# Experts' rows in tiles of two sizes, one ScalarE table set for Ln and Exp, and roundings without clamps

## What was changed

The sorted list gets eight tiles of 256 rows and then seven of 128 (2,944 rows in place of 3,840): an expert's rows fill whole tiles of 256 first, and the remainder goes into tiles of 128. If the tiles of 256 run out, the rest goes into tiles of 128. VectorE's sums for the places become longer. The tiles' loops are written out on all engines, with constants where registers held the index. ScalarE loads one set by hand that holds Ln and Exp where it loaded that of Ln before, ahead of the layer norms of the causal attention. Roundings whose result is within the bounds already lose their clamps, which takes one of two VectorE passes away in each place (activations of both quantised stages, attention output, weights of the cross attention, the hidden rows of the feed-forward). In the feed-forward a rounding now waits for the sum into x of the tile two earlier.

```diff
-ET = 2 * NT * P // SLOTS + NE - 1
+PAIRS = NT
+SINGLES = NE - 1
+ET = PAIRS + SINGLES
+SIZES = [SLOTS] * PAIRS + [P] * SINGLES
+STARTS = [sum(SIZES[:j]) for j in range(ET)]
+ROWS = sum(SIZES)
...
+            def rows_of(tensor, j):
+                return tensor[STARTS[j]:STARTS[j] + SIZES[j], :].rearrange("(b p) d -> p b d", p=P)
+
+            def rows_in(j):
+                sp.dma_start(xg[:, j % 2, 0:SIZES[j] // P], rows_of(xs, j)).then_inc(sem(f"xg{j % 2}_loaded"), 16)
+
+            def rows_out(j):
+                sp.wait_ge(sem("y_ready"), j + 3)
+                sp.dma_start(rows_of(ys, j), yb[:, j % 2, 0:SIZES[j] // P]).then_inc(sem(f"y{j % 2}_stored"), 16)
...
+            def hidden(layer, j):
+
+                n, u = SIZES[j], j % 2
+                e = act.value_load(eid[0:1, j:j + 1], min_val=0, max_val=NE - 1)
                 nc.scalar.copy(be[:, layer - 1, u, :], bT[:, bass.ds(e * FC + 32 * (layer - 1), FC)]).then_inc(sem("bias_ready"), 1)
-                act.wait_ge(sem("bias_ready"), i * 4 + (2 * u + layer))
+                act.wait_ge(sem("bias_ready"), 2 * j + layer)
                 for p in range(2):
-                    n = i * 4 + (2 * u + p)
-                    act.wait_ge(sem(f"l{layer}_psum"), n + 1)
-
-                    act.wait_ge(sem("h2_lo" if layer == 1 else "h1_lo"), n + 1)
+                    act.wait_ge(sem(f"l{layer}_psum"), 2 * j + p + 1)
+
+                    act.wait_ge(sem("h2_lo" if layer == 1 else "h1_lo"), 2 * j + p + 1)
                     for k in range(2):
-                        last = nc.scalar.activation(hf[:, p, SLOTS * k:SLOTS * k + SLOTS], bank[2 * (layer - 1) + p][:, SLOTS * k:SLOTS * k + SLOTS],
+                        last = nc.scalar.activation(hf[:, p, n * k:n * k + n], bank[2 * (layer - 1) + p][:, n * k:n * k + n],
                                                     ACT.Gelu, bias=be[:, layer - 1, u, 2 * p + k:2 * p + k + 1])
                     last.then_inc(sem(f"h{layer}_f32"), 1)
 
-            def expert_out(i, u):
-                act.wait_ge(sem("l3_psum"), i * 2 + (u + 1))
-                act.wait_ge(sem(f"y{u}_stored"), i * 16 + 16)
-                nc.scalar.copy(yb[:, u].rearrange("p b d -> p (b d)"), bank[4 + u][:]).then_inc(sem("y_ready"), 1)
+            def expert_out(j):
+                n, u = SIZES[j], j % 2
+                act.wait_ge(sem("l3_psum"), j + 1)
+                act.wait_ge(sem(f"y{u}_stored"), j // 2 * 16 + 16)
+                nc.scalar.copy(yb[:, u, 0:n // P].rearrange("p b d -> p (b d)"), bank[4 + u][:, 0:D * n // P]).then_inc(sem("y_ready"), 1)
 
             preload(ACT.Gelu)
-            hidden(1, 0, 0)
+            hidden(1, 0)
             act.wait_ge(sem("w_split_dve"), 6)
             nc.scalar.copy(wqb[:, :, 0].rearrange("p c h n -> p c (h n)"), wab[:].rearrange("p c h n -> p c (h n)")).then_inc(sem("wab_moved"), 1)
-            with act.Fori(0, ET // 2) as i:
-                for u in range(2):
-                    hidden(2, i, u)
-                    hidden(1, i + u, 1 - u)
-                    expert_out(i, u)
-            hidden(2, ET // 2, 0)
-            expert_out(ET // 2, 0)
-            preload(ACT.Ln)
+            for j in range(ET):
+                hidden(2, j)
+                if j + 1 < ET:
+                    hidden(1, j + 1)
+                expert_out(j)
+            nc.scalar.preload_act_table_set("natural_log_exp_and_others")
...
+            burst((nc.vector.tensor_scalar(tl[:, 0, :], pre[:, NT, :], 1.0 / SLOTS, -0.5 / SLOTS, ALU.mult, ALU.add),
+                   nc.vector.tensor_scalar(tl[:, 1, :], pre[:, NT, :], 1.0 / P, 0.5 - 0.5 / P, ALU.mult, ALU.add),
+                   nc.vector.tensor_tensor(sel[:], rank, pre[:, 0:NT, :], ALU.add)))
+            then(nc.vector.tensor_scalar(tl[:], tl[:], ROUND, None, ALU.add))
+            then(nc.vector.tensor_scalar(tl[:], tl[:], -ROUND, None, ALU.add))
+            before = cst["before"].rearrange("p (e f) -> p e f", e=NE)
+            burst(nc.vector.tensor_tensor(tri[:, w], before, tl[:, w, :].unsqueeze(1).to_broadcast([P, NE, NE]), ALU.mult) for w in range(2))
+            then(nc.vector.tensor_reduce(cum[:, :, 1:NE + 1], tri[:], AX.X, ALU.add))
+            then(nc.vector.tensor_scalar(cum[:, 0, 1:NE + 1], cum[:, 0, 1:NE + 1], float(PAIRS), float(SLOTS), ALU.min, ALU.mult))
+            burst((nc.vector.scalar_tensor_tensor(cum[:, 1, 1:NE + 1], cum[:, 0, 1:NE + 1], -2.0 / SLOTS, cum[:, 1, 1:NE + 1], ALU.mult, ALU.add),
+                   nc.vector.tensor_tensor(seg[:, 0, :], cum[:, 0, 1:NE + 1], cum[:, 0, 0:NE], ALU.subtract),
+                   nc.vector.tensor_scalar(seg[:, 1, :], cum[:, 0, 0:NE], -1.0, None, ALU.add)))
+            over_experts = lambda k: seg[:, k, :].unsqueeze(1).to_broadcast([P, NT, NE])
+            burst((nc.vector.tensor_scalar(seg[:, 2, :], cum[:, 1, 0:NE], float(P), float(PAIRS * SLOTS), ALU.mult, ALU.add),
+                   nc.vector.tensor_tensor(late[:], sel[:], over_experts(0), ALU.is_gt)))
+            then(nc.vector.tensor_tensor(seg[:, 2, :], seg[:, 2, :], cum[:, 0, 1:NE + 1], ALU.subtract))
+            burst((nc.vector.tensor_tensor(late[:], late[:], over_experts(2), ALU.mult),
+                   nc.vector.tensor_tensor(sel[:], sel[:], over_experts(1), ALU.add)))
+            then(nc.vector.tensor_tensor(sel[:], sel[:], late[:], ALU.add))
             burst(nc.vector.tensor_tensor(pick[:, r], pick[:, r], sel[:], ALU.mult) for r in range(2))
             burst(nc.vector.tensor_reduce(posf[:, r], pick[:, r], AX.X, ALU.add) for r in range(2))
-            nc.vector.tensor_copy(pos[:], posf[:]).then_inc(sem("route_ready"), 1)
-
-            then(nc.vector.tensor_tensor(eidg[:], cst["iota"].unsqueeze(2).to_broadcast([P, 16, NE - 1]),
-                                         tl[:, 1, 0:NE - 1].unsqueeze(1).to_broadcast([P, 16, NE - 1]), ALU.is_ge))
-            then(nc.vector.tensor_reduce(eidf[:], eidg[:], AX.X, ALU.add))
+            then(nc.vector.tensor_scalar(over[:], posf[:], float(ROWS), -float(ROWS - (PAIRS - 1) * SLOTS), ALU.is_ge, ALU.mult))
+            nc.vector.tensor_tensor(pos[:], posf[:], over[:], ALU.add).then_inc(sem("route_ready"), 1)
...
+            def split_hidden(layer, j):
+                n = SIZES[j]
+                h = packed((h1 if layer == 1 else h2)[:], n)
                 for p in range(2):
-                    n = i * 4 + (2 * u + p)
-                    hi = h[:, 0, 2 * p:2 * p + 2, :].rearrange("p f n -> p (f n)")
-                    dve.wait_ge(sem(f"h{layer}_f32"), n + (1 + CREDIT))
-                    nc.vector.tensor_copy(hi, hf[:, p, :]).then_inc(sem("h_hi"), 1)
-                    dve.wait_ge(sem("h_hi"), i * 8 + (4 * u + 2 * layer + p - 1))
-                    nc.vector.tensor_tensor(h[:, 1, 2 * p:2 * p + 2, :].rearrange("p f n -> p (f n)"), hf[:, p, :], hi, ALU.subtract).then_inc(sem(f"h{layer}_lo"), 1)
-
-            split_rows(0, 0)
-            split_rows(0, 1)
-            split_hidden(1, 0, 0)
-            with dve.Fori(0, ET // 2 - 1) as i:
-                for u in range(2):
-                    split_hidden(2, i, u)
-                    split_hidden(1, i + u, 1 - u)
-                    split_rows(i + 1, u)
-            last = ET // 2 - 1
-            split_hidden(2, last, 0)
-            split_hidden(1, last, 1)
-            split_rows(last + 1, 0)
-            split_hidden(2, last, 1)
-            split_hidden(1, last + 1, 0)
-            split_hidden(2, last + 1, 0)
+                    hi, lo = (h[:, part, 2 * p:2 * p + 2, :].rearrange("p f n -> p (f n)") for part in range(2))
+                    dve.wait_ge(sem(f"h{layer}_f32"), 2 * j + p + (1 + CREDIT))
+                    nc.vector.tensor_copy(hi, hf[:, p, 0:2 * n]).then_inc(sem("h_hi"), 1)
+                    dve.wait_ge(sem("h_hi"), 4 * j + 2 * layer + p - 1)
+                    nc.vector.tensor_tensor(lo, hf[:, p, 0:2 * n], hi, ALU.subtract).then_inc(sem(f"h{layer}_lo"), 1)
+
+            split_rows(0)
+            split_rows(1)
+            split_hidden(1, 0)
+            for j in range(ET):
+                split_hidden(2, j)
+                if j + 1 < ET:
+                    split_hidden(1, j + 1)
+                if j + 2 < ET:
+                    split_rows(j + 2)
...
-                then(nc.vector.tensor_scalar(xn[:], xn[:], -ROUND, 127.0, ALU.add, ALU.min))
-                nc.vector.tensor_scalar(xi[:], xn[:], low, None, ALU.max).then_inc(sem("xi_ready"), 1)
+                nc.vector.tensor_scalar(xi[:], xn[:], -ROUND, None, ALU.add).then_inc(sem("xi_ready"), 1)
...
+                dve.wait_ge(sem("x6_added"), i * 2 + (u + 1))
                 nc.vector.tensor_scalar(fsd[:, u, 3:4], fsd[:, u, 1:2], fws[:, 2, 2:3], None, ALU.mult).then_inc(sem("fq_step"), 1)
-                nc.vector.tensor_scalar(fq[:, u, :], fq[:, u, :], -ROUND, 127.0, ALU.add, ALU.min).then_inc(sem("fq_step"), 1)
-                dve.wait_ge(sem("fq_step"), i * 4 + (2 * u + 2))
```

(129 more changed lines are left out.)

33 lines of the change are left out of this document (6 added, 27 removed).

## What the kernel has to compute

```python
# mixture of experts: 1024 tokens, 8 experts, two per token
gate_weights = jax.nn.softmax(gate_logits, axis=-1)
topv, topi = jax.lax.top_k(gate_weights, TOPK)
h = jax.nn.gelu(jnp.einsum('bsd,ndh->nbsh', x, W1) + b1[:, None, None, :], approximate=False)
h = jax.nn.gelu(jnp.einsum('nbsh,nhf->nbsf', h, W2) + b2[:, None, None, :], approximate=False)
eo = jnp.einsum('nbsf,nfd->nbsd', h, W3) + b3[:, None, None, :]
out = jnp.einsum('nbsd,bsn->bsd', eo, comb)      # comb: topv at the chosen experts
# activations of the cross attention, then those of the feed-forward
s = jnp.maximum(jnp.max(jnp.abs(x), axis=-1, keepdims=True) / 127.0, 1e-08)
return jnp.clip(jnp.round(x / s), -127.0, 127.0) * s
s = jnp.max(jnp.abs(x), axis=-1, keepdims=True) / 127.0 + EPS
xq = jnp.clip(jnp.round(x / s), -128.0, 127.0)
```

## The kernel as it stood

| what | value |
|---|---|
| profiled execution, its own time | 772.0 us |
| its span in the trace | 770.2 us |
| TensorE matmuls busy | 595.7 us (77% of the span) |
| TensorE weight loads busy | 430.4 us (56%) |
| VectorE busy | 454.6 us (59%) |
| ScalarE busy | 321.1 us (42%) |
| GpSimd busy | 256.3 us (33%) |
| chain that ended last: TensorE, VectorE, GpSimd, ScalarE | 52%, 18%, 14%, 9% |
| mean granted TensorE clock | 0.88 |

### Its profile

How to read it: one execution, slowest core, us unless ns; L and a number is a source line. 1 busy time by engine, 2 the same in 40 slices (tenths; PEclk the granted TensorE clock), 3 DMA queues, 4 the chain that set the end, 5 groups by cost and what they waited for, 6 DMA issues and landing times.

```text
span 770.2 us, 12674 instructions
## 1 busy us (share of the span) xinstructions
PE 595.7 (77%) x4239; PEld 430.4 (56%) x4242; DVE 454.6 (59%) x1000; ACT 321.1 (42%) x755; POOL 256.3 (33%) x297
## 2 busy tenths in 40 slices
PE   3947897456399999999967989989888367654675
PEld 3546343344288888888733656656576245543333
DVE  3677999674445554555364353634546656866784
ACT  1411200425243333333274662736555355645543
POOL 4940678648200000000266881936713100110000
PEclk9979898556599999999997999999999689995785
DMA  7693301438431111111130000000000400000000
GB/s 275 223 366 133 114 0 54 165 114 286 160 97 54 37 45 54 54 35 36 55 113 5 1 1 0 1 1 1 0 1 2 163 2 2 2 2 1 7 20 27
DMA packets 34250, 52.17 MB, mean 68 GB/s; under 512 B 3096, under 2 KB 24160, under 8 KB 33824
## 3 DMA queue, kind: packets, MB, share of 16 engines
q1 hardware_dynamic: 31680, 43.49, 16.9%
q0 software_dynamic: 2528, 8.13, 2.9%
HBM read 40.60 MB, written 11.01 MB: 67 GB/s over the span
## 4 chain that ended last, share of the span: by engine, by line
PE 52%; DVE 18%; POOL 14%; ACT 9%; issue 4%; DMA 2%; SPq 0%; ACTq 0%; DVEq 0%
PE bank L1544 16%; PE bank L1557 5%; PE bank L1712 4%; POOL sm L513 3%; POOL rq L506 3%; POOL sorted_rows L488 3%; POOL qs L508 2%; POOL rq L504 2%; PE bank L1423 2%; PE bank L1957 2%; PE bank L1452 2%; PE bank L1454 2%; PE bank L1453 2%; DVE xn L915 1%; ACT pT L809 1%
## 5 line engine op out<-in xcount | busy, mean ns | idle before, releaser
L656 ACT ACTIVATE hf<-bank,be 128x256 f32<-128x256 f32 x120 | 50.3, 470 | 83.4 <-PE bank L1544 70.8
L1544 PE MATMUL bank<-h,wsp 128*128 128x256 f16 x720 | 81.3, 273 | 2.0 <-DVE h L1094 1.4
L494 POOL DMA_INDIRECT yg<-expert_rows,pos x16 | 15.5, 970 | 185.2 <-DMA expert_rows<-yb 180.6
L1544 PEld LDWEIGHTS bank<-h,wsp 128*128 x720 | 69.4, 98 | 12.0 <-issue 3.7
L1092 DVE CAST h<-hf 128x512 f16<-128x512 f32 x60 | 25.6, 427 | 64.6 <-ACT hf L656 63.1
L712 ACT ACTIVATE sm<-sm,nm 128x128 f32<-128x128 f32 x128 | 49.8, 393 | 1.0 <-DVE nm L1215 1.0
L476 POOL TENSOR_TENSOR kvp<-xnT,cxT 128x512 f32<-128x512 f32 x32 | 35.7, 1137 | 42.9 <-issue 33.4
L453 POOL TENSOR_TENSOR wsp<-wraw,wsp 128x512 f16<-128x512 f32 x40 | 45.9, 1180 | 8.4 <-ACT wsp L566 8.1
L566 ACT CAST wsp<-wraw 128x2048 f16<-128x2048 f32 x12 | 22.6, 1900 | 61.1 <-DMA wraw<-in_L_ffn_W 61.1
L1212 DVE SCALAR_TENSOR_TENSOR sm<-bank,const 128x512 f32<-128x512 f32 x32 | 22.1, 692 | 38.9 <-PE bank L1679 38.9
L1544 PE MATMUL bank<-xgT,wsp 128*128 128x256 f16 x360 | 43.1, 278 | 0.1
(11 more groups left out here) (295 smaller groups left out, 1371.4 us busy)
## 6 DMA issues: line engine op xcount, KB each, us to landing
wraw<-in_L_ffn_W SPq DMA_DIRECT2D x16, 512.0 KB, 4.4
wraw<-in_L_ffn_W SPq DMA_DIRECT2D x8, 1024.0 KB, 5.7
sorted_rows<-early POOLq DMA_DIRECT2D x2, 1920.0 KB, 15.7
xg<-sorted_rows SPq DMA_DIRECT2D x15, 256.0 KB, 2.8
expert_rows<-yb SPq DMA_DIRECT2D x15, 256.0 KB, 2.2
cxT<-in_ctxT SPq DMA_DIRECT2D x2, 1024.0 KB, 7.3
tap<-in_taps SPq DMA_DIRECT2D x1, 2048.0 KB, 13.8
x<-in_x SPq DMA_DIRECT2D x1, 1024.0 KB, 5.8
```

The costliest lines, as they stand in the source:

```text
L656: last = nc.scalar.activation(hf[:, p, SLOTS * k:SLOTS * k + SLOTS], bank[2 * (layer - 1) + p][:, SLOTS * k:SLOTS * k + SLOTS], ACT.Gelu, ...
L1544: last = nc.tensor.matmul(b[:, SLOTS * (f % 2):SLOTS * (f % 2) + SLOTS], w[a_][:, c, P * f:P * f + P], inp[:, b_, c, :], start=(c == 0 and ...
```

## A guess before measuring

TensorE was taken to bound the expert stage. From 768.3 us, 31 (tiles), 9 (tables), 2.5, 2 and 0.5 (clamps) came off and 2 (routing) was added: 725 us, 8 in 10 between 714 and 737.

## On the chip

The edit saved 4.4% of the run time.

| kernel | median us | runs |
|---|---|---|
| before | 768.24 | 765.99 to 768.36 |
| after | 732.87 | 732.23 to 735.39 |

The ratio is 0.956 (95% interval 0.9534 to 0.9586), 35 us less. The profiled execution of the kernel after has a span of 731.0 us, 39.2 us under that of before, whose profiled execution (772.0 us) lies 4 us over its median.

A forecast was written before the change was run, and what follows sets the result against it.

The forecast's parts named there:

- TensorE bounds the expert stage, and all that a tile saves is on the path: Expert stage: TensorE stands in no gap worth naming; tile savings all lie on the path, as the gather waits for the last tile.
- A small tile takes 6.4 us, at 67 ns a pair, so seven save 31 us: Expert layers 1 and 2: 72 pairs at 67 ns take 4.8 us, a 128-row tile 6.4 us; seven save 31 us.
- the 56 to 79 ns that had been considered: Feed-forward pairs of 128 columns: matmuls start about 56 ns apart, loads 79 ns; seven tiles save 36 or 25 us.
- Ten of eleven table loads go, seven of them on the path, for 9 us: Behind the gather, ten of eleven table loads of 1.28 us go; the chain of waits holds seven, so 9 us.
- Clamps: 2.5 us in the activations, 2 us in the feed-forward, 0.5 us elsewhere: Rounding's second pass: activations save twice 1.23 us, feed-forward about 2 us (first and last passes), attention output and weights 0.5 us.
- Routing adds 2 us: Ahead of the scatter, places in the sorted list need some ten more VectorE steps of 0.2 us: plus 2 us.
- Fewer rows to clear and store are off the path: Sorted list's rows: clearing and storing fewer was said to be off the path, with no saving counted.
- The written-out loops were named as the danger, at 1.2 us a tile: Fifteen expert tiles: TensorE waits 1.2 us each for instructions; with small tiles as long as large, 774 us; slower 0.02.
- the 25 us of the slowest pace considered: Seven small expert tiles: saving of 25 us if pairs in layers 1 and 2 run at 79 ns.

## Review

### Why the prediction was right, and where it missed

**The measured outcome.** The kernel takes 732.87 us in place of 768.24. Most of the 35 us come from the experts' tiles: with the fifteen large tiles put back and the rest of the change kept, it took 758.52 us, 25.6 us more, of which 21.8 us lie ahead of the gather in the traces. Seven tiles of half the rows take about 8.57 us each in place of 11.04. They take no less because TensorE's sequencer works out the weights' addresses from the expert number: with a fixed expert in the small tiles, which leaves those operations out, a small tile took 5.56 us and the kernel 712.13 us. The rest comes from the table loads, 7 to 10 us by the run with two tables again, and from the clamps, which no run removed alone.

**TensorE bounds the expert stage, and all that a tile saves is on the path.** Right. ScalarE and VectorE were busy 2.3 and 2.5 us of 6.6 in a small tile, and layer 3 waited for the split of the hidden values only twice, 1.0 us in all. The fixed expert took 3.0 us from a small tile; the stage got 19.1 us shorter by it and the kernel 20.7 us.

**A small tile takes 6.4 us, at 67 ns a pair, so seven save 31 us.** This is the step that missed. The pair took 92 ns in layers 1 and 2 (4.33 + 1.14 + 1.13 us for 72), the tile 8.57 us, and seven tiles saved 7 x 2.47 = 17 us; with large tiles 0.12 us shorter each and an earlier end of the last one, the stage from the first matmul of layer 1 to the gather got 20.5 us shorter. The pace had been taken from eight transposes in the feed-forward with fixed addresses, and 92 ns lies outside the 56 to 79 ns that had been considered. In the experts' layers two register operations of 46 ns stand among every three pairs. In tiles of 256 rows they cost nothing that shows: a pair takes 109 ns there, and 256-column matmuls with fixed addresses (layer 3 with the fixed expert, 1.31 us for 12) take 109 ns too. They start up to 1.9 us ahead of their matmuls there. In tiles of 128 rows that lead shrinks to 0.10 us and they set the pace: they start 124 ns apart (median), and two such steps are 248 ns for three pairs, or 83 ns a pair; longer steps in between make it 92. With only 64 columns moved in each pair the operations were still 124 ns apart and the pair took 92 ns, so it isn't the time of the columns with 46 ns added for each operation. What makes a step 124 ns long stays open. For a stream without such operations even 67 ns was too much: it ran at 56 ns.

The Trainium skill, page "TensorE: Matmul & The Clock Gate", section "Back-to-back issue gap", gives about 81 ns for a sustained pair of load and matmul of 128 columns and, for a lone matmul, columns / 2.4 + 2.5 ns, that is 56 ns. The traces here have 56 ns in a sustained stream of 72 pairs with fixed addresses and 92 ns with addresses from registers; neither is 81.

**Ten of eleven table loads go, seven of them on the path, for 9 us.** Right in size, wrong in the count: all eleven went, as the load of the joint set stands in the place of an earlier one. Of the eleven the chain of before holds six, 7.7 us; the seventh load in it is that of Silu's table ahead of the feed-forward, and the kernel after makes it as well. With the loads put back the kernel took 742.59 us, 9.7 us more by the medians and 7.4 us by the ratios to before. The Trainium skill, page "ScalarE: Activation LUTs", section "Table sets: the hidden batching unit", says that one set holds both Ln and Exp; the trace of the kernel after agrees, with one load for all of them once that set is loaded by hand. A load took 1283 ns, the figure of that page's section "What ACT_TABLE_LOAD costs".

**Clamps: 2.5 us in the activations, 2 us in the feed-forward, 0.5 us elsewhere.** Half right for the activations, which were called surely on the path twice: ahead of the feed-forward the pass of 1.24 us left the chain, but ahead of the cross attention it was never in it. There the chain goes through the broadcast of the scales on TensorE, and from the row maxima to the end of that broadcast both kernels take 9.1 us. Too small for the feed-forward, from whose first matmuls to the end the two traces have 59.3 and 55.5 us, 3.8 us less. With the transposes ahead of them it is 62.5 us in the trace of before and 56.9 to 58.4 us in the seven traces without clamps. The pass of 0.68 us was counted only where it stood in the chain of before, at the first and last tiles; VectorE's work on a tile lies between the matmuls in the tiles between as well, which is the likely reason and not shown. The 0.5 us elsewhere is smaller than what the cross attention's stretch varies by between traces. No run removed the clamps alone, and the 10 us (7 to 14) that the run with large tiles gives for tables and clamps together leaves their share wide.

**Routing adds 2 us.** Right in kind, a little less in size: from the gate's count matmuls to the first scatter it took 8.00 us in place of 6.59, 1.4 us more.

**Fewer rows to clear and store are off the path.** In doubt. From the first scatter to the first matmul of layer 1 the kernel after took 35.70 us and the one before 37.18; with the large tiles put back it was 37.77 us, in the six traces of kernels with both tile sizes 34.8 to 35.8. So about 2 us on the path go with the tiles, which the prediction put at nothing; which of their rows or transfers it is, no run shows.

**The written-out loops were named as the danger, at 1.2 us a tile.** They did no harm, and no run shows such a cost: large tiles follow each other in 10.92 us (five tiles from 221.79 to 276.37 us) in place of 11.04 (twelve from 223.34 to 355.81 us).

**Why the total held.** The sum had 29 us for tiles and routing and 14 us for tables and clamps, 43 us in all. Measured were 35 us; the first part gave 22 us by the traces and 26 by the medians, the second 10 us (7 to 14) by the medians and 17 by the marks behind the gather, in traces that are 39.2 us apart. The largest single error is the pair's pace in the small tiles. That 732.9 us, 8 us over the point of 725, still lies inside 714 to 737 owes something to luck: the tiles' own saving of 17 us lay under the 25 us of the slowest pace considered, and the shorter large tiles, the earlier end of the stage and a larger gain in the feed-forward made up for part of it.

### What to carry to other kernels

Price a short matmul from a row with the same kind of address: a stream whose weight addresses come from a register holds sequencer operations that a row of matmuls doesn't list. Here they started 124 ns apart (median) and cost nothing behind pairs of 109 ns, but they paced pairs of 128 columns, which run at 56 ns without them. Ask for them by the line's instructions, and look whether the weight-load path has gaps while no other engine is waited for. Where run-time addresses are needed for short tiles, count the register operations per matmul; that fewer of them would make such a tile faster is what these numbers suggest, and the only run that tells is the one with none. Where Ln and Exp alternate, count the table loads, look which of them stand in the chain and which function each is for, and put them into one set.

### What the runs showed that was not expected

- A load of 64 weight columns of 16 bits took 106 ns, one of 128 columns 96 ns. The Trainium skill, page "TensorE: Matmul & The Clock Gate", section "Weight-path perf modes — Fast Weight Load (FWL) and DoubleRow", says that the fast load is on when the number of weights is 128 and the type isn't fp32. That fits a narrower load that isn't faster; its section "LDWEIGHTS (loading the stationary operand)" would give 53 ns for 64 columns, an estimate from columns / 1.2, and the 106 ns measured contradict it.
- With only 64 columns moved in each pair, TensorE's granted clock fell from 1.00 to 0.57 and 0.61 over layer 3 of two small tiles, a mix of its two levels of 2.4 and 1.2 GHz, although "PE busy" read over 90% before and after. The pairs, paced by the sequencer, kept their 92 ns, while twelve matmuls of 256 columns took 2.53 us in place of 1.48.
- Two loads of the same weights next to each other cost as much as when another load stands between them: with the three passes of the small tiles in another order the kernel took 735.86 us against 732.87, within the spread of both, and it had the same 720 register operations.
